# A causal-window attention head's scores, split by key-tile parity over the two row halves of TensorE

### What does this kernel compute?

```python
for l in range(2):                                  # called twice: 4 layers in all
    h = shift_token(x)                              # second half of the features from the row before
    q, k, v = split(h @ wqkv[l], 3)                 # 8 heads of 64
    q, k = rotary_xpos(l2norm(q) * qs, l2norm(k) * ksc)
    # window 512: query i sees keys j with 0 <= i - j <= 512
    sim  = where(0 <= i - j <= 512, (8 * q) @ k.T, -max)
    x = x + (softmax(sim) @ v) @ wo[l]
    ...                                             # shift, layer norm, gated gelu MLP
```

### Which lines change?

The keys of even tiles stay as they were; those of odd tiles are stored with the two heads of each pair exchanged between rows 0 to 63 and 64 to 127. q is kept in both orders (`qf`, `qfs`). A head's scores become one product with the key tiles of the query tile's parity (up to 3 tiles) and one with the others (up to 2), on different row halves and in different PSUM banks. The order of key tiles in the score row, the mask and the products with v follow. ScalarE's `act_qk` makes four copies for an even tile and five for an odd one, where it made two.

```diff
--- before.py
+++ after.py
@@ -67,8 +67,8 @@
     out = np.zeros((128, 5 * 128), np.float32)
     u = np.arange(128)[:, None]
     rr = np.arange(128)[None, :]
-    for c in range(5):
-        qk = 128 * (4 - c) + rr - u
+    for c, age in enumerate((4, 2, 0, 3, 1)):
+        qk = 128 * age + rr - u
         out[:, c * 128:(c + 1) * 128] = ((qk >= 0) & (qk <= WIN)).astype(np.float32)
     return out.astype(BF)
 
@@ -132,8 +132,20 @@
 def ktiles(t):
-    return list(range(max(0, t - 4), t + 1))
+    return list(range(max(t % 2, t - 4), t + 1, 2)) + list(range(max(1 - t % 2, t - 3), t, 2))
+
+
+def keven(t):
+    return min(3, t // 2 + 1)
+
+
+def s_count(i):
+
+    cl, r = i // (NT * FH), i % (NT * FH)
+    return 2 * (i + 1) - cl * FH - min(r + 1, FH)
 
 
 class Region:
@@ -241,11 +253,12 @@
         self.b2f = n.put("b2f", [2, D], F32)
         self.b2h = n.put("b2h", [2, 2, D], BF16)
         self.cq = a.put("cq", [128, 2, 2, NT * 64], BF16)
-        self.kf = a.put("kf", [128, 4, T], BF16)
+        self.kf = a.put("kf", [128, 4, 2, T // 2], BF16)
         self.v1 = a.put("v1", [128, NT, FH * 65], BF16)
         self.xs = a.put("xs", [128, 2, NF, 129], BF16)
         self.cast = a.put("cast", [128, 2, D], BF16)
         self.qf = a.put("qf", [128, 2, 512], BF16)
+        self.qfs = a.put("qfs", [128, 2, 512], BF16)
         self.ex = a.put("ex", [128, 2, 640], BF16)
         self.at = a.put("at", [128, 2, 640], BF16)
         self.mx = a.put("mx", [128, 8], F32)
@@ -298,7 +311,7 @@
         self.tb = [b.bitcast(BF16) for b in bank]
         self.PT = self.tb[7]
 
-        self.sreg = [self.PS[:, 0:640], self.PS[:, 1024:1664]]
+        self.sreg = [self.PS[:, 0:1024], self.PS[:, 1024:2048]]
         self.avr = [b[:, 320:385] for b in bank[4:6]]
         self.qkp = self.PS[:, 3072:4096]
         self.pa, self.pg = bank[0:3], bank[3:6]
@@ -698,24 +711,31 @@
             i = e.transpose(self.tb[7][:, c * 128:(c + 1) * 128], self.qpb[:, c * 128:(c + 1) * 128], self.ident[:])
         i.then_inc(s["a_qkT"], 1)
 
+    def s_reg(self, i):
+
+        t = i // FH % NT
+        ne = keven(t)
+        return self.sreg[i % 2][:, 512 - ne * 128:512 + (len(ktiles(t)) - ne) * 128]
+
     def pe_s(self, e, cl, i):
 
         s = self.sems
         g, h = i // FH, i % FH
-        t, hp, hc = g % NT, 64 * (h % 2), h // 2
-        m = len(ktiles(t))
+        t, hc = g % NT, h // 2
+        m, ne = len(ktiles(t)), keven(t)
         if h == 0:
             e.wait_ge(s["a_qk"], g + 1)
         if i >= 2:
             e.wait_ge(s["a_ex"], i - 1)
-        q = self.qf[hp:hp + 64, t % 2, hc * 128:(hc + 1) * 128]
-        kv = self.kf[hp:hp + 64, hc, :]
-        lo = (t + 1 - m) * 128
-        if m == 5:
-            e.matmul(self.sreg[i % 2][:, 0:512], q, kv[:, lo:lo + 512], start=True, stop=True)
-            e.matmul(self.sreg[i % 2][:, 512:640], q, kv[:, lo + 512:lo + 640], start=True, stop=True).then_inc(s["a_S"], 1)
-        else:
-            e.matmul(self.sreg[i % 2][:, 0:m * 128], q, kv[:, lo:lo + m * 128], start=True, stop=True).then_inc(s["a_S"], 1)
+        reg = self.s_reg(i)
+        for k, n, col in ((0, ne, 0), (1, m - ne, ne)):
+            if n:
+                par = (t + k) % 2
+                half = (h + par) % 2
+                q = (self.qfs if par else self.qf)[64 * half:64 * half + 64, t % 2, hc * 128:(hc + 1) * 128]
+                hi = (t - k) // 2 + 1
+                kv = self.kf[64 * half:64 * half + 64, hc, par, (hi - n) * 128:hi * 128]
+                e.matmul(reg[:, col * 128:(col + n) * 128], q, kv, start=True, stop=True).then_inc(s["a_S"], 1)
 
     def pe_pT(self, e, cl, i):
         s = self.sems
@@ -1109,19 +1129,19 @@
 
     def dve_max(self, e, cl, i):
         s = self.sems
-        m = len(ktiles(i // FH % NT))
-        e.wait_ge(s["a_S"], i + 1)
+        e.wait_ge(s["a_S"], s_count(i))
         if i >= 4:
             e.wait_ge(s["a_ex"], i - 3)
-        e.reduce_max(self.mx[:, i % 4:i % 4 + 1], self.sreg[i % 2][:, 0:m * 128], axis=AX.X, negate=True).then_inc(s["a_mx"], 1)
+        e.reduce_max(self.mx[:, i % 4:i % 4 + 1], self.s_reg(i), axis=AX.X, negate=True).then_inc(s["a_mx"], 1)
 
     def dve_at(self, e, i):
         s = self.sems
-        m = len(ktiles(i // FH % NT))
+        t = i // FH % NT
+        m, lo = len(ktiles(t)), 3 - keven(t)
         e.wait_ge(s["a_pT"], i + 1)
         if i >= 2:
             e.wait_ge(s["a_av"], i - 1)
-        e.tensor_tensor(self.at[:, i % 2, 0:m * 128], self.tb[4 + i % 2][:, 0:m * 128], self.maskf[:, (5 - m) * 128:640],
+        e.tensor_tensor(self.at[:, i % 2, 0:m * 128], self.tb[4 + i % 2][:, 0:m * 128], self.maskf[:, lo * 128:(lo + m) * 128],
                         ALU.mult).then_inc(s["a_at"], 1)
 
     def dve_rc(self, e, g):
@@ -1446,7 +1466,16 @@
         s, t = self.sems, g % NT
         e.wait_ge(s["a_qkT"], g + 1)
         e.copy(self.qf[:, t % 2, :], self.tb[7][:, 0:512])
-        e.copy(self.kf[:, :, t * 128:(t + 1) * 128], self.tb[7][:, 512:1024].rearrange("p (c u) -> p c u", u=128)).then_inc(s["a_qk"], 1)
+        qT = self.tb[7][:, 0:512]
+        e.copy(self.qfs[0:64, t % 2, :], qT[64:128])
+        e.copy(self.qfs[64:128, t % 2, :], qT[0:64])
+        kf = self.kf[:, :, t % 2, t // 2 * 128:(t // 2 + 1) * 128]
+        kT = self.tb[7][:, 512:1024].rearrange("p (c u) -> p c u", u=128)
+        if t % 2:
+            e.copy(kf[0:64], kT[64:128])
+            e.copy(kf[64:128], kT[0:64]).then_inc(s["a_qk"], 1)
+        else:
+            e.copy(kf, kT).then_inc(s["a_qk"], 1)
 
     def act_exp(self, e, i):
         s = self.sems
@@ -1454,7 +1483,7 @@
         e.wait_ge(s["a_mx"], i + 1)
         if i >= 2:
             e.wait_ge(s["a_pT"], i - 1)
-        e.activation(self.ex[:, i % 2, 0:m * 128], self.sreg[i % 2][:, 0:m * 128], AF.Exp,
+        e.activation(self.ex[:, i % 2, 0:m * 128], self.s_reg(i), AF.Exp,
                      bias=self.mx[:, i % 4:i % 4 + 1]).then_inc(s["a_ex"], 1)
 
     def act_av(self, e, i):
```

### What does the profiler show before the change?

How to read it: one execution, slowest core, us unless ns; L and a number is a source line. 1 busy time by engine, 2 the same in 40 slices (tenths; PEclk the granted TensorE clock), 3 DMA queues, 4 the chain that set the end, 5 groups by cost and what they waited for, 6 DMA issues and landing times.

```text
span 4308.7 us, 61518 instructions; the slowest of 8 cores (4281.8 to 4308.7 us)
## 1 busy us (share of the span) xinstructions
PE 3359.0 (78%) x19888; PEld 1647.5 (38%) x20256; DVE 1809.0 (42%) x3463; ACT 1238.3 (29%) x2410; POOL 1073.9 (25%) x1095
## 2 busy tenths in 40 slices
PE   0788599997885989937899048859899788599994
PEld 0344244443442444414444024424444344244441
DVE  6577321215774222133554357753221367532112
ACT  2555120205551211013232145522111255311110
POOL 2333231213332322022110023333312233233110
PEclk9999799998997999967998579969999899799997
DMA  6000491830004918052000500029556000286444
GB/s 131 1 2 9 43 115 12 81 54 1 1 4 43 119 14 79 7 118 42 1 1 1 127 1 2 2 20 104 54 50 85 1 1 2 21 92 65 45 41 156
DMA packets 413563, 188.17 MB, mean 44 GB/s; under 512 B 379414, under 2 KB 379670, under 8 KB 413260
## 3 DMA queue, kind: packets, MB, share of 16 engines
q0 software_dynamic: 394272, 137.63, 30.7%
q1 hardware_dynamic: 18988, 46.59, 3.3%
HBM read 304.77 MB, written 16.79 MB: 75 GB/s over the span
## 4 chain that ended last, share of the span: by engine, by line
PE 63%; DVE 13%; issue 9%; ACT 5%; DMA 4%; POOL 3%; SPq 1%; DVEq 1%; ACTq 0%; POOLq 0%
PE PS L811 27%; PE PS L800 14%; PE PS L686 4%; DVE a_c L1099 3%; PE PS L753 3%; PE PS L727 2%; DVE a_at L1124 2%; PE PS L954 2%; DVE a_rn L1107 2%; POOL m_nrm L544 2%; PE PS L980 2%; DMA n_xio<-x 1%; PE PS L738 1%; PE PS L968 1%; PE PS L675 1%
## 5 line engine op out<-in xcount | busy, mean ns | idle before, releaser
L811 PE MATMUL PS<-m_ln,m_w1b 128*128 128x512 bf16 x5392 | 1206.4, 383 | 21.1 <-DVE m_ln L1237 7.8
L811 PEld LDWEIGHTS PS<-m_ln,m_w1b 128*128 128x128 bf16 x5504 | 540.8, 98 | 681.1 <-issue 43.6
L800 PE MATMUL PS<-m_w2b,m_h 128*128 128x512 bf16 (+1 forms) x2756 | 624.9, 383 | 48.2 <-DMA m_w2b<-b2hl 44.9
L1171 DVE SCALAR_TENSOR_TENSOR m_h<-PS,c_b1a,m_gbf 128x512 bf16<-128x512 f32 (+1 forms) x352 | 264.1, 750 | 886.0 <-ACT m_gbf L1495 886.0
L531 POOL DMA_DIRECT2D m_w1b<-fw x352 | 310.9, 892 | 965.0 <-PE PS L811 935.4
L1495 ACT ACTIVATE m_gbf<-PS,c_b1g 128x512 bf16<-128x512 f32 (+1 forms) x352 | 241.8, 687 | 969.5 <-PE PS L811 969.4
L1457 ACT ACTIVATE a_ex<-PS,a_mx 128x640 bf16<-128x640 f32 (+4 forms) x512 | 374.1, 732 | 468.3 <-DVE a_mx L1116 396.5
L800 PEld LDWEIGHTS PS<-m_w2b,m_h 128*128 128x128 bf16 (+1 forms) x2816 | 268.3, 99 | 399.5 <-issue 102.4
L686 PE MATMUL PS<-a_wqkv,a_xs 128*128 128x512 bf16 x1452 | 394.5, 398 | 22.4 <-issue 13.2
L1116 DVE TENSOR_REDUCE a_mx<-PS 128x1 f32<-128x640 f32 (+4 forms) x512 | 375.3, 734 | 42.4 <-PE PS L718 31.2
L1124 DVE TENSOR_TENSOR a_at<-PS,c_maskf 128x640 bf16<-128x640 bf16 (+4 forms) x512 | 229.1, 447 | 361.8 <-PE PS L727 354.8
(11 more groups left out here) (152 smaller groups left out, 3357.7 us busy)
## 6 DMA issues: line engine op xcount, KB each, us to landing
m_w1b<-fw POOLq DMA_DIRECT2D x336, 256.0 KB, 5.9
m_w2b<-fw POOLq DMA_DIRECT2D x84, 256.0 KB, 7.3
n_xio<-x SPq DMA_DIRECT2D x32, 512.0 KB, 5.2
a_wqkv<-fw_qkv POOLq DMA_DIRECT2D x32, 384.0 KB, 18.7
x2spill<-c_X SPq DMA_DIRECT2D x16, 512.0 KB, 31.0
n_xio<-x2spill SPq DMA_DIRECT2D x16, 512.0 KB, 4.9
y<-c_X SPq DMA_DIRECT2D x16, 512.0 KB, 8.6
l_wst<-aw_qkv POOLq DMA_DIRECT2D x24, 256.0 KB, 4.3
```

The lines of the kernel that those rows point to most:

```text
L800: i = e.matmul(reg, self.h2[0:kj, j, tt * 128:(tt + 1) * 128], self.w2b[0:kj, j, oh * 512:(oh + 1) * 512], start=(j == 0), stop=(j == NH - 1))
L811: i = e.matmul(reg, w[:, fc, :], self.ln2[:, fc, off:off + 512], start=(fc == 0), stop=(fc == NF - 1))
L1171: e.scalar_tensor_tensor(self.h2[0:wj, j, th * 512:(th + 1) * 512], self.pa[r % 3][0:wj, :], self.b1a_pp[0:wj, l * NH + j:l * NH + j + 1], ...
```

### What were the times without the change?

| what | value |
|---|---|
| device time, median of 3 runs | 4313.15 us (4289.67 to 4526.98) |
| profiled execution: its own time | 4310.46 us |
| profiled execution: span of its slowest core | 4308.7 us |
| TensorE matmul busy | 3359.0 us (78%) |
| VectorE busy | 1809.0 us (42%) |
| ScalarE busy | 1238.3 us (29%) |
| mean granted TensorE clock, slowest core | 0.896 |
| in 1100 to 1200 us (attention): PE, DVE, ACT busy | 82.38, 72.06, 58.10 us of 100 |

### Did it help?

Change in run time: +3.3%.

| what | before | after |
|---|---|---|
| device time, ratio | 1 | 1.0329, 95% interval 1.0207 to 1.0451 |
| profiled execution: its own time | 4310.46 us | 4441.72 us |
| profiled execution: span of the slowest core | 4308.7 us | 4439.9 us |
| the four attention stages, median of the 8 cores | 1356 us | 1494 us |
| everything else, same cores (median) | 2945 us | 2933 us |

What follows compares the result with a forecast made beforehand. With no attention engine full, the chain of waits passing from engine to engine was taken to set the pace, 20.91 us per full tile. 4313 + 62 (copies) - 25 (scores) gave about 4350 us, 0.9% slower, range 4300 to 4400 us.

Steps and rivals of the forecast that it cites:

- scores overlapped: Attention stages: score products on different row halves overlap, gaining about 0.45 us per tile, about 25 us over some 50 full-width tiles.
- delay by the copies: Attention stages: ScalarE's added copies lengthen the tile, 76 us for 60 tiles, taken as 60 to 65 us after partial absorption.
- lower clock: TensorE in attention: no term in the sum; only the score saving was taken as twice where the clock is down.
- the scores hold TensorE for 0.38 us: Attention chain: two products of 512 and 128 columns on one row half take 0.32 and 0.06 us; overlap saves about 0.15.
- few heads have them on the chain: Attention tile: only two of eight heads have scores on the chain; with the rotation, VectorE sets the pace.
- nearly all of the copies' time lands on the tile: Middle of the attention chain: added copies lengthen even tiles by 1.0 us and odd ones by 1.5 us.
- slack of TensorE: Attention tiles seeing few key tiles: TensorE had 0.2 us of slack, so part of the copies' time is absorbed.
- a copy of half the partitions costs 0.5 us: ScalarE's added copies: length goes by elements per partition, so 64 partitions by 512 elements take 0.5 us each.
- The term of 76 us: Added copies in attention: 1.0 us per even and 1.5 us per odd tile, 76 us for 60 tiles.
- The way named as strongest for the other side: Attention: exponentials start earlier in nearly all heads, copies fall into ScalarE's idle time, ending near 4260 us; no separate chance.
- the 72 us named with it: Attention: shorter scores start each exponential 0.15 us earlier, by eight heads by 60 tiles.

### Why was the prediction wrong?

The change made the kernel 3.3% slower (ratio 1.0329, 1.0207 to 1.0451); 0.9% was forecast, with 4400 us as the upper bound, and the profiled execution took 4441.72 us.

The main cause: two or three more copies stand in the step in which ScalarE copies the next tile's transposed q and k out of PSUM, in front of the end of the k copy that TensorE waits for, and lengthen that wait from 17.5 to 105 us in all. With the copies alone, and the scores as before, the kernel took 1.0394 times its time; with the same number of copies of the same size, but from SBUF and at a head where ScalarE idles, 1.0005. The wait costs twice, once as delay and once through TensorE's clock. Split by the runs, in us of the four attention stages on the median core:

| term | forecast | measured | from |
|---|---|---|---|
| scores overlapped | -25 | -18 | stages with the new scores alone, 1338, less 1356 before |
| delay by the copies | +62 | +82 | change with TensorE kept busy in the wait, 1420, less 1338 |
| lower clock | none | +74 | changed kernel, 1494, less the 1420 with the wait filled |
| sum | +37 | +138 | 1494 less 1356 |

The step that failed is the clock, which the sum put at nothing: with +64 us instead of +138 the time would have been about 4377 us, inside the range. The split between the last two terms is not exact: with the wait filled the stages' clock was about 0.92, with the new scores alone 0.90, so at an equal clock the delay would be somewhat more than 82 us.

- That the scores hold TensorE for 0.38 us and that the halves overlap: right. They now hold it for 0.27 us, so 0.11 us of the 0.38 are saved and not the forecast 0.15. That few heads have them on the chain fits: of the 42 us or more that all pairs save, 18 us arrive in the stages, and the new scores alone made the kernel 0.9942 times as long. The "TensorEngine Tiling (Array Packing)" page of the Trainium skill (Key Properties) says that different tiles of the array can run their weight loads and products in parallel; the trace agrees, the two products starting together at 1290.74 us.
- That nearly all of the copies' time lands on the tile: right in the main. The added copies take about 100 us (below), and the wait grew by 87 us. The 0.2 us counted there as slack of TensorE was already a wait for the k copy (0.24 us at 1240.74 us) and could absorb nothing.
- That a copy of half the partitions costs 0.5 us, as it has the same elements per partition: the duration does not shrink (0.58 us), but the distance to the next is 0.59 us and not 0.49, as such copies do not overlap their neighbours. From the first copy to the exponential, an odd tile takes 2.99 us (1299.28 to 1302.27) and before 0.96 us (1239.40 to 1240.36): 2.03 us for three copies, not 1.5. An even tile takes 2.27 us (1278.29 to 1280.56), 1.31 us more for two copies, not 1.0. The term of 76 us would have been about 100, of which 82 arrived. The forecast cut its 76 us to 62 for tiles with few keys, by the same share, so this term missed by the price of a copy alone.
- What was left out, and failed the range: the clock. The prediction took the score time at the lower clock into account, but held the clock itself fixed, without a reason. TensorE's wait at this place went from 0.24 us to 1.5 and 2.15 us, and on a core 37 stretches at 1.2 GHz now begin less than 4 us behind the copy, where 2 did. The time at 1.2 GHz in these stages rose from 255 to 408 us per core. Filling the wait with idle products removed nearly all of those stretches (2 or 3 left), brought that time to 238 us and gave back 74 us in these stages. The Trainium skill describes the pattern in "TensorE: Matmul & The Clock Gate", HAM oscillation, for a loop in which a wait for a transfer, longer than the 2 us of products between two waits, recurs in every pass, so that each pass starts at the half clock. The trace shows the same pattern at a much smaller share of waiting, 1.53 and 2.15 us in tiles of some 22 us: the granted clock was 0.50 from 1304.0 to 1307.4 us.
- The way named as strongest for the other side was that the copies fall into ScalarE's idle time. That is true of head 4 and false of head 5, where they were put; the chain of waits of before already ran through both copies of that step. The shorter scores brought 18 us in the stages, not the 72 us named with it (and 4313 less 72 is 4241 us, not near 4260).

### What carries over to other kernels?

Look at what waits for the last instruction of a group before adding one in front of it: as many copies of the same size cost 3.9% ahead of a waited-for copy and 0.05% (within its interval) one head earlier, where ScalarE idles. That was a test of the place only: the real second order of q could not be copied there, as the next tile's q is not transposed yet. A ScalarE copy on half the partitions was not half a copy here (0.58 against 0.60 us), so a layout that needs both halves exchanged pays at least two full copies. And where a change lengthens a wait of TensorE that comes once per tile, price the clock as well as the wait; here the two were nearly equal, 74 and 82 us.

### What did the runs show of the hardware?

- 64-partition copies by ScalarE start 0.59 us apart, 128-partition ones 0.48 us apart, at the same 512 elements per partition and 0.58 to 0.61 us each; it made no difference whether a 64-partition copy changed its partitions. A full copy followed by a half one is no closer (0.61 us, 1299.28 to 1299.89), and two 64-partition copies from SBUF took 1.25 us together. Why the halves do not overlap was not tried.
- TensorE's clock does not follow the wait smoothly. A wait of some 0.7 us per tile (one more full copy) brought none of the low stretches behind the copy, and had fewer of them in all than the kernel before (37 against 46, clock 0.92 against 0.90 to 0.91 in these stages); waits of 1.53 and 2.15 us, in even and odd tiles, brought 37. Why the short one had fewer was not settled; it fits that its 24 us of additional wait cost only 11 us (14 us in the stages).
